# All five engine queues of a two-layer graph network reordered, with the same instructions

## What was changed

Each body lists the same steps in another order, and the point at which a pass begins is moved: the last normalisation of a graph's second feed-forward layer ends one pass later (`f = t-2`), which adds one pass after the last. On TensorE the value products, the turns and the probability transposes are grouped in another way, and the second head group's output (`pe_av_all`, `pe_av_one`, `pe_av_more` with 1) moves from behind the next graph's GAT start to before the first scores of the next graph. The queue of transfers gets its own order and uses the same pass structure.

```diff
--- before.py
+++ after.py
...
@@ -273,18 +279,23 @@
             sp.wait_ge(*res_set[3](g, 2))
             sp.dma_start(out[g].rearrange("(k p) n -> p k n", p=P), norm[3][:]).then_inc(stored.sem, 16)
 
-        def sp_body(sp, t, gat, att1, ff1):
-
-            if gat:
-                sp_features(sp, t + 3)
-                sp_edges0(sp, t + 3)
-                sp_nodes(sp, t + 3)
-            if att1:
-                sp_edges1(sp, t + 1)
-                sp_reach(sp, t + 1)
-            if ff1:
-                sp_store(sp, t - 1)
-
+        def sp_body(sp, t, nxt, gat, ff0, att1, ff1, old):
+
+            a, b, c, d, e, f = t + 1, t, t + 2, t - 1, t + 3, t - 2
+            if att1:
+                sp_reach(sp, b)
+            if gat:
+                sp_nodes(sp, c)
+            if nxt:
+                sp_features(sp, e)
+                sp_edges0(sp, e)
+            if old:
+                sp_store(sp, f)
+            if ff0:
+                sp_edges1(sp, a)
+
+
+            pass
 
         def product(ps_out, left, right, first, last):
 
@@ -545,67 +556,74 @@
                                             start=(k == 0), stop=(k == C - 1))
             last.then_inc(wo_done.sem, 1)
 
-        def pe_body(pe, t, nxt, gat, ff0, att1, ff1):
-
-            a, b, c, d, e = t + 1, t, t + 2, t - 1, t + 3
+        def pe_body(pe, t, nxt, gat, ff0, att1, ff1, old):
+
+            a, b, c, d, e, f = t + 1, t, t + 2, t - 1, t + 3, t - 2
             if ff0:
                 pe_up(pe, a, 0, 1)
                 pe_up(pe, a, 0, 2)
+            if att1:
+                pe_scores(pe, b, 1)
+            if ff0:
                 pe_up(pe, a, 0, 3)
-            if att1:
-                pe_scores(pe, b, 1)
-            if ff0:
                 pe_down(pe, a, 0, 0, 0)
+            if ff1:
+                pe_turn(pe, d, 2)
             if gat:
                 pe_gat_mix(pe, c, 0)
                 if isinstance(t, int) and t == -1:
                     pe_up_setup(pe, 1)
-            if ff1:
-                pe_turn(pe, d, 2)
             if ff0:
                 pe_down(pe, a, 0, 0, 1)
                 pe_down(pe, a, 0, 1, 0)
-                pe_down(pe, a, 0, 1, 1)
             if gat:
                 pe_gat_wh1(pe, c, 1)
                 if isinstance(t, int) and t == -1:
                     pe_qk_setup(pe)
-            if att1:
+            if ff0:
+                pe_down(pe, a, 0, 1, 1)
+            if att1:
+                pe_prob_turn(pe, b, 1, 0)
+                pe_prob_turn(pe, b, 1, 1)
                 pe_v(pe, b, 0)
+                pe_v(pe, b, 1)
+            if ff1:
+                pe_up(pe, d, 1, 0)
+            if att1:
                 pe_flag(pe, b)
-                pe_prob_turn(pe, b, 1, 0)
-                pe_v(pe, b, 1)
                 pe_v_more(pe, b)
-                pe_prob_turn(pe, b, 1, 1)
             if ff0:
                 pe_turn(pe, a, 1)
                 if isinstance(t, int) and t == -1:
                     pe_v_setup(pe, 1)
             if ff1:
-                pe_up(pe, d, 1, 0)
+                pe_up(pe, d, 1, 1)
+                pe_up(pe, d, 1, 2)
             if att1:
                 pe_av_all(pe, b, 0)
                 pe_av_one(pe, b, 0)
-                pe_av_more(pe, b, 0)
-            if ff1:
-                pe_up(pe, d, 1, 1)
-                pe_up(pe, d, 1, 2)
-                pe_up(pe, d, 1, 3)
             if gat:
                 pe_gat_mix(pe, c, 1)
                 if isinstance(t, int) and t == -2:
                     pe_v_setup(pe, 0)
             if ff1:
+                pe_up(pe, d, 1, 3)
+            if att1:
+                pe_av_more(pe, b, 0)
+            if ff1:
                 pe_down(pe, d, 1, 0, 0)
             if ff0:
                 pe_qk(pe, a)
+            if att1:
+                pe_av_all(pe, b, 1)
+                pe_av_one(pe, b, 1)
+                pe_av_more(pe, b, 1)
+            if ff0:
+                pe_scores(pe, a, 0)
+            if gat:
+                pe_turn(pe, c, 0)
             if ff1:
                 pe_down(pe, d, 1, 0, 1)
-            if ff0:
-                pe_scores(pe, a, 0)
-            if gat:
-                pe_turn(pe, c, 0)
-            if ff1:
                 pe_down(pe, d, 1, 1, 0)
             if nxt:
                 pe_gat_rows(pe, e)
@@ -616,18 +634,13 @@
                 pe_gat_wh1(pe, e, 0)
                 if isinstance(t, int) and t == -3:
                     pe_up_setup(pe, 0)
-            if att1:
-                pe_av_all(pe, b, 1)
-                pe_av_one(pe, b, 1)
-                pe_av_more(pe, b, 1)
             if ff0:
                 pe_prob_turn(pe, a, 0, 0)
+                pe_prob_turn(pe, a, 0, 1)
+            if att1:
+                pe_wo(pe, b)
             if gat:
                 pe_up(pe, c, 0, 0)
-            if att1:
-                pe_wo(pe, b)
-            if ff0:
-                pe_prob_turn(pe, a, 0, 1)
 
 
         def act_gat_pre(act, g, l):
@@ -701,65 +714,70 @@
                 act.activation(norm[n][:, i, :], norm[n][:, i, :], ACT.Identity, bias=centre[n][:, i:i + 1],
                                scale=rstd[n][:, i:i + 1]).then_inc(norm_set[n].sem, 1)
 
-        def act_body(act, t, nxt, gat, ff0, att1, ff1):
-
-            a, b, c, d, e = t + 1, t, t + 2, t - 1, t + 3
+        def act_body(act, t, nxt, gat, ff0, att1, ff1, old):
+
+            a, b, c, d, e, f = t + 1, t, t + 2, t - 1, t + 3, t - 2
+            if att1:
+                act_prob_turned(act, b, 0, 1)
             if gat:
                 act_gat_exp(act, c, 0)
-            if att1:
-                act_prob_turned(act, b, 0, 1)
-            if ff0:
+            if ff0:
+                act_hidden(act, a, 0, 0)
                 act_hidden(act, a, 0, 1)
                 act_hidden(act, a, 0, 2)
+            if ff1:
+                act_norm_end(act, d, 2)
+            if ff0:
                 act_hidden(act, a, 0, 3)
-            if ff1:
-                act_norm_end(act, d, 2)
+            if att1:
+                act_prob(act, b, 1, 0)
+            if ff1:
                 act_turned(act, d, 2)
             if att1:
-                act_prob(act, b, 1, 0)
                 act_prob(act, b, 1, 1)
             if gat:
                 act_gat_pre(act, c, 1)
+            if att1:
+                act_prob_turned(act, b, 1, 0)
+            if old:
+                act_norm_end(act, f, 3)
+            if ff0:
+                act_norm_end(act, a, 1)
+            if gat:
                 act_gat_wh(act, c, 1)
-            if att1:
-                act_prob_turned(act, b, 1, 0)
-            if ff0:
-                act_norm_end(act, a, 1)
-                act_turned(act, a, 1)
-            if gat:
                 act_gat_exp(act, c, 1)
                 if isinstance(t, int) and t == -2:
                     act_qkv_setup(act)
                     act_up_setup(act, 1)
                     act_down_setup(act, 1)
+            if ff0:
+                act_turned(act, a, 1)
             if ff1:
                 act_hidden(act, d, 1, 0)
             if att1:
-                act_ao(act, b, 0)
                 act_prob_turned(act, b, 1, 1)
             if ff1:
                 act_hidden(act, d, 1, 1)
                 act_hidden(act, d, 1, 2)
+            if att1:
+                act_ao(act, b, 0)
+            if ff1:
                 act_hidden(act, d, 1, 3)
             if ff0:
                 act_qk(act, a)
             if gat:
                 act_norm_end(act, c, 0)
                 act_turned(act, c, 0)
+            if att1:
+                act_ao(act, b, 1)
             if ff0:
                 act_prob(act, a, 0, 0)
                 act_prob(act, a, 0, 1)
             if nxt:
                 act_gat_wh(act, e, 0)
                 act_gat_pre(act, e, 0)
-            if att1:
-                act_ao(act, b, 1)
             if ff0:
                 act_prob_turned(act, a, 0, 0)
-            if ff1:
-                act_norm_end(act, d, 3)
-            if gat:
-                act_hidden(act, c, 0, 0)
 
 
         def dve_gat_in(dve, g):
@@ -928,9 +946,17 @@
             dve.tensor_tensor(ao[:, hg, :], ps_ao[:, 0, hg * N:(hg + 1) * N], rec_rows[:, hg, :],
                               ALU.mult).then_inc(ao_set.sem, 1)
 
-        def dve_body(dve, t, nxt, gat, ff0, att1, ff1):
-
-            a, b, c, d, e = t + 1, t, t + 2, t - 1, t + 3
+        def dve_body(dve, t, nxt, gat, ff0, att1, ff1, old):
+
+            a, b, c, d, e, f = t + 1, t, t + 2, t - 1, t + 3, t - 2
+            if gat:
+                dve_gat_score(dve, c, 0)
+                if isinstance(t, int) and t == -2:
+                    dve_bias_setup(dve, 0)
+            if ff1:
+                dve_norm(dve, d, 2)
+            if att1:
+                dve_reach(dve, b)
             if gat:
                 dve_gat_wh(dve, c, 0)
                 dve_gat_split(dve, c, 0)
@@ -938,11 +964,7 @@
                     dve_qkv_lo_setup(dve)
```

(219 more changed lines are left out.)

## The program it belongs to

```python
def _L0_gnn_ref(x, adj, W1, a1, W2, a2, w_ff1, b_ff1, w_ff2, b_ff2, g_ln1, b_ln1, g_ln2, b_ln2):
    def _gat(h, adj, W, a, out_features):
        Wh = jnp.matmul(h, W)
        Wh1 = jnp.matmul(Wh, a[:out_features])
        Wh2 = jnp.matmul(Wh, a[out_features:])
        e = jax.nn.leaky_relu(Wh1 + jnp.swapaxes(Wh2, 1, 2), negative_slope=ALPHA)
        scores = jnp.where(adj > 0, e, NEG)
        att = jax.nn.softmax(scores, axis=1)
        return jnp.matmul(att, Wh)
    residual = x
    h = _gat(x, adj, W1, a1, Fout)
    h = _gat(h, adj, W2, a2, W2.shape[1])
    h = _layernorm(residual + h, g_ln1, b_ln1)
    ff = jnp.matmul(jax.nn.relu(jnp.matmul(h, w_ff1) + b_ff1), w_ff2) + b_ff2
    return _layernorm(h + ff, g_ln2, b_ln2)

def _L1_gnn_ref(src, adj_matrix, Wq, bq, Wk, bk, Wv, bv, Wo, bo, W1, b1, W2, b2, g1, beta1, g2, beta2):
    ...
    attn = jax.nn.softmax(jnp.einsum('bhid,bhjd->bhij', q, k) / np.sqrt(dh), axis=-1)
    for r in range(Wv.shape[0]):
        v_r = (src @ Wv[r] + bv[r]).reshape(Bb, Nn, h, dh).transpose(0, 2, 1, 3)
        mask = (adj_matrix == r)[:, None]
        out = out + jnp.einsum('bhij,bhjd->bhid', attn * mask, v_r)
    attn_out = out.transpose(0, 2, 1, 3).reshape(Bb, Nn, Dm) @ Wo + bo
    x = _ln(src + attn_out, g1, beta1)
    ff = jax.nn.gelu(x @ W1 + b1, approximate=False) @ W2 + b2
    return _ln(x + ff, g2, beta2)
```

## Baseline

| what | before |
| --- | --- |
| time, median of 3 (lowest to highest) | 3101.26 us (3100.94 to 3101.5) |
| span of the profiled execution | 3098.5 us |
| mean granted TensorE clock | 0.995 of full speed |
| TensorE busy | 3011.6 us, 97% |
| VectorE busy | 2245.4 us, 72% |
| ScalarE busy | 2427.6 us, 78% |
| GpSimd busy | 1885.4 us, 61% |
| chain of waits that ended last, by engine | TensorE 86%, VectorE 6%, ScalarE 3%, GpSimd 1% |

### Its profile

How to read it: one execution, slowest core, us unless ns; L and a number is a source line. 1 busy time by engine, 2 the same in 40 slices (tenths; PEclk the granted TensorE clock), 3 DMA queues, 4 the chain that set the end, 5 groups by cost and what they waited for, 6 DMA issues and landing times.

```text
span 3098.5 us, 78637 instructions
## 1 busy us (share of the span) xinstructions
PE 3011.6 (97%) x26980; PEld 2705.9 (87%) x26980; DVE 2245.4 (72%) x4975; ACT 2427.6 (78%) x6218; POOL 1885.4 (61%) x1747
## 2 busy tenths in 40 slices
PE   6899999999999999999999999999999999999996
PEld 5788988988988988988888888888888889889885
DVE  5677777777777777777777777777777777777763
ACT  3688888788788778878878878878878888887874
POOL 3356666666666666665665665665665665666664
PEclk9999999999999999999999999999999999999998
DMA  3000010010010010100100100100100100100100
GB/s 145 25 29 27 24 34 27 24 34 27 24 34 20 30 30 20 34 30 21 34 27 24 34 27 24 34 27 24 34 27 24 34 27 24 34 27 24 34 12 15
DMA packets 101943, 93.54 MB, mean 30 GB/s; under 512 B 14736, under 2 KB 101008, under 8 KB 101776
## 3 DMA queue, kind: packets, MB, share of 16 engines
q1 hardware_dynamic: 101904, 93.00, 9.6%
HBM read 76.17 MB, written 16.78 MB: 30 GB/s over the span
## 4 chain that ended last, share of the span: by engine, by line
PE 86%; DVE 6%; issue 3%; ACT 3%; POOL 1%; DVEq 0%; DMA 0%; POOLq 0%; SPq 0%; ACTq 0%
PE ps_f L291 11%; PE ps_f L293 10%; PE ps_f L292 10%; PE ps_ao L497 8%; PE ps L291 5%; PE ps L292 5%; PE ps L293 5%; PE ps L477 4%; PE ps L487 4%; PE ps_ao L544 4%; PE ps_g L293 3%; PE ps_g L292 3%; PE ps_g L291 3%; ACT norm L701 2%; PE ps_ao L291 2%
## 5 line engine op out<-in xcount | busy, mean ns | idle before, releaser
L1046 POOL TENSOR_TENSOR hid_lo<-hid_full,hid_hi 128x512 fp32r<-128x512 f32 x512 | 692.0, 1355 | 364.5 <-ACT hid_hi L664 345.6
L1023 POOL TENSOR_TENSOR rstd<-vareps,neg_half 128x2 f32<-128x2 f32 x256 | 217.8, 851 | 612.1 <-DVE vareps L836 612.1
L291 PE MATMUL ps_f<-down_w_hi,hid_hi 128*128 128x256 f32 x2048 | 588.4, 287 | 1.2 <-POOL hid_lo L1046 1.1
L292 PE MATMUL ps_f<-down_w_lo,hid_hi 128*128 128x256 f32 x2048 | 570.5, 279 | 0.0
L293 PE MATMUL ps_f<-down_w_hi,hid_lo 128*128 128x256 f32 x2048 | 569.9, 278 | 0.0
L681 ACT ACTIVATE prob<-ps,s_least 128x256 f32<-128x256 f32 x1024 | 468.7, 488 | 6.2 <-DVE s_least L884 5.3
L291 PEld LDWEIGHTS ps_f<-down_w_hi,hid_hi 128*128 128x128 f32 x2048 | 385.5, 188 | 23.3 <-issue 19.9
L884 DVE TENSOR_REDUCE s_least<-ps 128x4 f32<-128x1024 f32 x256 | 309.8, 1210 | 120.1 <-PE ps L477 120.0
L293 PEld LDWEIGHTS ps_f<-down_w_hi,hid_lo 128*128 128x128 f32 x2048 | 388.3, 190 | 0.0
L292 PEld LDWEIGHTS ps_f<-down_w_lo,hid_hi 128*128 128x128 f32 x2048 | 385.8, 188 | 0.0
L664 ACT ACTIVATE hid_hi<-hid_full 128x512 fp32r<-128x512 f32 x512 | 323.7, 632 | 16.2
(11 more groups left out here) (161 smaller groups left out, 9572.1 us busy)
## 6 DMA issues: line engine op xcount, KB each, us to landing
adj_in<-adj_keys SPq DMA_DIRECT2D x128, 256.0 KB, 2.8
xT_in<-x_features SPq DMA_DIRECT2D x64, 256.0 KB, 2.7
norm<-x_nodes SPq DMA_DIRECT2D x64, 256.0 KB, 2.7
out_nodes<-norm SPq DMA_DIRECT2D x64, 256.0 KB, 2.1
row_vectors<-all_row_vectors SPq DMA_DIRECT2D x1, 1536.0 KB, 10.8
raw_up<-L_w_ff SPq DMA_DIRECT2D x1, 1024.0 KB, 8.6
raw_down<-L_w_ff SPq DMA_DIRECT2D x1, 1024.0 KB, 10.9
raw_v<-L_Wv SPq DMA_DIRECT2D x4, 256.0 KB, 9.7
```

The lines of the kernel that those rows point to most:

```text
L291: nc.tensor.matmul(ps_out, left[0], right[0], start=first, stop=False)
L292: nc.tensor.matmul(ps_out, left[0], right[1], start=False, stop=False)
L1046: pool.tensor_tensor(hid[1][:, 2 * m:2 * m + 2, :], hid_full[:, 2 * m:2 * m + 2, :], value(hid[0][:, 2 * m:2 * m + 2, :]), ALU.subtract).t ...
```

## Expected

The prediction took TensorE to bound the steady passes; two waits of some 0.33 and 0.40 us, 0.73 us a pass over about 62 passes, give 45 us, plus a few us from grouping: 3052 us, range 3030 to 3092.

## On the chip

Change in run time: -1.4%.

| what | before | after |
| --- | --- | --- |
| time, median (lowest to highest) | 3101.38 us (3100.94 to 3102.55) | 3059.83 us (3058.11 to 3061.27) |
| ratio, 95% interval | | 0.9864 (0.985 to 0.9878) |
| span of the profiled execution | 3098.5 us | 3056.3 us |
| one pass | 46.80 us | 45.95 us |
| first scores start, last scores start | 89.3, 3035.4 us | 97.0, 2996.0 us |

A forecast was written before the change was run, and what follows sets the result against it.

The forecast's parts named there:

- TensorE bounds the passes, and only its waits can be given back: Steady passes: TensorE is busy for nearly all of 46.80 us, so reordering the same instructions returns only its waits.
- Both waits vanish: TensorE's waits at the turn (some 0.33 us) and the reciprocals' transposes (0.40 us) should go, behind hidden groups placed ahead.
- 0.73 us a pass, times 62, makes 45 us: Steady passes: the two TensorE waits, 0.73 us a pass together, come back in full over about 62 passes, 45 us.
- Grouping transposes and outputs spares a few more us: On TensorE, attention outputs and transposes stand together more often, claimed to spare a few more us.
- Nothing else changes but the extra pass at the end: Whole kernel: nothing else is removed, and the extra pass at the end holds only one graph's last normalisation.
- VectorE's split stays short because GpSimd waits for reciprocals: Ahead of the second mix: GpSimd waits during scores and split, both run short, split ends about 0.5 us early.
- The feared way to a slower kernel: Split meets GpSimd's work, operations stretch 1 us each, mix waits about 1.5 us a pass, near 3150 us; slower: 0.10.

## Review

### Why the gain was near the forecast, and which steps missed

**The cause.** The kernel fell from 3101.4 to 3059.8 us, 0.85 us in each steady pass, because TensorE, which sets the pace, now has work of its own in front of the two places where it waited in each pass, and because the other engines' answers still come in time for that order. The two places are the turn (the transposes of the first normalised rows, which waited for ScalarE) and the transposes of the reciprocals (which waited for VectorE's low half of that turn); the work is groups of hidden products. Neither half of the cause is enough. With the groups moved in the kernel before and no other queue changed, the kernel took 3138.0 us, as TensorE then waited for ScalarE elsewhere. In the kernel after with only the groups put back it took 3169.0 us, with both waits there again. One small part of VectorE's order is needed for most of the gain: the place of two small reciprocals, for which GpSimd waits while VectorE splits the second scores into high and low halves for the second mix (the product of attention and features). With them moved ahead of the split, and nothing else changed, the kernel took 3093.6 us, so 34 of the 41.5 us were gone.

**TensorE bounds the passes, and only its waits can be given back: the first half right.** Its chain share went from 86% to 96%, at a granted clock of 1.00 in the steady passes. The 97% busy on the profile's page had hidden 0.73 us of waits a pass, since a row lasts 0.28 us and the next starts after 0.11 us. The Trainium skill says in "Perfetto Trace Analysis", section "Identifying the Most-Contended Engine", that the busy share of matmuls is not a good measure of how close a kernel is to the roofline, because the work is pipelined. The trace agrees: TensorE's busy share rose by only one point, to 98%. The second half is too narrow: an order also changes how fast the same products follow one another, as the failed step below shows.

**Both waits vanish: right.** The turn starts 0.11 us behind the last product and the reciprocals' transposes 0.12 us behind theirs.

**0.73 us a pass, times 62, makes 45 us: the step that failed.** The time came out near it, but not by that sum, and that is in part luck: the waits paid less than their length, the rest of the order paid more than forecast, and the first passes took some of it back. With one group of hidden products more ahead of the reciprocals in the kernel before, their wait of 0.40 us a pass went, and the time stayed at 3100.9 us, since 82 products behind it then started every 118 ns instead of every 113 ns. With both waits taken away in the kernel before and room made on ScalarE and VectorE, 16 us came back, 0.32 us a pass. So these waits did not pay their own length there: 0.22 us went into a slower start of the products, and a little seems to have come back as small waits for ScalarE (the first query product started 0.19 us behind the row before it instead of 0.12 us). The whole change gained 0.85 us a pass, so some 0.5 us lie in the rest of the order. The new place of the second head's outputs carries about 0.13 us of it: with them put back, without a new wait, the kernel took 3065.7 us. The other 0.4 us or so were not separated by any run. Counted from start to start, the down products took 11.45 us a pass before and 11.17 us after, and the mixes, queries and keys together 0.35 us more than before; which change of place does this stays open.

**Grouping transposes and outputs spares a few more us: not shown.** With the value products put back between the two halves of the probability transposes the kernel took 3060.4 us, the same.

**Nothing else changes but the extra pass at the end: missed at the other end.** The first scores start at 97.0 us instead of 89.3 us, so 7.7 us of a 49.9 us gain went into the first passes. The end became 2.8 us shorter. The granted clock isn't the main reason for the later start. In the first and second 50 us it was 0.99 and 0.88 before, and 0.76 and 0.76 after; but the kernel before with the groups moved, which changes nothing ahead of the first scores, had a lower clock yet, 0.69 and 0.75, and began its scores at 91.3 us, and the kernel after with the groups put back, at 1.00 and 0.79, began them at 95.5 us. Four traces with the first passes of before lie at 87.8 to 91.3 us, six with those of after at 94.5 to 98.7 us. What in the new first passes takes the time was not tried.

**VectorE's split stays short because GpSimd waits for reciprocals: right, and needed for most of the gain.** The split's end was put 0.5 us ahead of the mix; it was 0.72 us. One part was too bright: the split's first two operations ran beside GpSimd's affine (the scaling of normalised rows) and took 1.00 us together, where 0.62 us was seen with GpSimd idle; in the kernel before they took 1.96 us. The low halves took 0.88 us for two.

**The feared way to a slower kernel**, a split that meets GpSimd's work, did not come about in this order. It is real: moving the two reciprocals ahead of the split brought it, at 0.60 us a pass and not 1.5 us.

The Trainium skill's "GPSIMD Engine Reference", section "Specifications", says that GpSimd's SBUF interfaces are shared with VectorE, and that instructions of VectorE in a 2-port mode or with two SBUF inputs contend. The traces agree: the split's low half with two SBUF inputs went from 0.44 to 0.95 us on average beside GpSimd, while the low half of the turn, which reads one of its inputs from PSUM, took 0.69 us in each of its 128 executions in the kernel after, also in the one shown with GpSimd at work beside it.

### What to carry to other kernels

When one engine is full, look at the waits in its timeline, not at its busy share, and move work of the same engine in front of them; then check that each other engine still answers before the new need, since the same move alone made this kernel 36 us slower. Keep GpSimd off an operation of VectorE that the full engine is waiting for: the place of a tiny operation that GpSimd waits on can do this without any new instruction. Don't book a wait that is taken away at its full length before the pass has been measured, and look at the first passes as well as the steady ones.

### What the hardware showed that was not expected

The same products of 256 columns start every 113 ns in some stretches and every 118 ns in others, at a granted clock of 1.00 in both, in whole stretches of 10 to 94 products. In the kernel before, behind a wait of 0.40 us, 94 in a row ran at 113 ns, and with the wait taken away 82 of them ran at 118 ns. A wait just ahead is not needed, though: in the kernel after, 24 down products behind the first mix, with no wait ahead of them, started every 114 ns. Averaged over three passes it was 115.0 ns with the hidden groups put back in the kernel after (the longest waits, 1.8 us a pass), 115.1 ns in the kernel before, 115.8 ns in the kernel after, 116.2 ns with the two reciprocals moved ahead of the split (a wait of some 0.5 us), and 116.7 ns in the kernel before with the reciprocals' wait alone taken away. So the average does not follow the waits. What sets the pitch stays open.
